# Pairwise dots: a load ring of three, a TensorE loop of six units, and stores issued by ScalarE

### What does this kernel compute?

```python
def reference(x):                       # x: (16384, 32, 128) fp32
    dot = jnp.einsum('bnd,bmd->bnm', x, x)
    iu, ju = jnp.triu_indices(32, k=1)
    return dot[:, iu, ju]               # (16384, 496)
```

### Which lines change?

The load ring has three buffers instead of four. The first load goes in four parts into the last buffer of the ring and is handled by TensorE outside its loop; the loop then has 21 turns of three loads (six units). ScalarE issues each store itself, behind a wait on its own copies; SyncE issues the loads alone.

```diff
@@ -34,11 +34,12 @@
 UNITS_PER_LOAD = 2
 LOADS = UNITS // UNITS_PER_LOAD
 LOAD_COLS = UNITS_PER_LOAD * UNIT_COLS
-LOAD_RING = 4
+LOAD_RING = 3
 PARTS = 4
 PART_COLS = LOAD_COLS // PARTS
 TILES_PER_PART = PART_COLS // TILE_COLS
 PE_TURN = LOAD_RING * UNITS_PER_LOAD
+PE_TURNS = (LOADS - 1) // LOAD_RING
 
 
 UNITS_PER_GROUP = 14
@@ -65,6 +66,7 @@
 
 
 
+        first_loaded = [sem(f"first_loaded{part}") for part in range(PARTS)]
         x_loaded = [sem(f"x_loaded{b}") for b in range(LOAD_RING)]
         later_loaded = [sem(f"later_loaded{part}") for part in range(1, PARTS)]
         dots_ready = sem("dots_ready")
@@ -80,14 +82,15 @@
 
         @block.tensor
         def _(pe):
-            def dots(b, unit, turn):
+
+            def dots(b, unit, before, wait_part):
                 slot = unit % SLOTS
 
-                pe.wait_ge(squares_turned, (turn * PE_TURN + b * UNITS_PER_LOAD + unit + 1) * MEMBERS)
+                pe.wait_ge(squares_turned, (before + unit + 1) * MEMBERS)
                 for t in range(TILES_PER_UNIT):
                     part, other = divmod(unit * TILES_PER_UNIT + t, TILES_PER_PART)
-                    if b == LOAD_RING - 1 and part > 0 and other == 0:
-                        pe.wait_ge(later_loaded[part - 1], turn * 16 + 16)
+                    if other == 0:
+                        wait_part(part)
                     for half in range(TILE_COLS // PAIR_COLS):
                         first = unit * UNIT_COLS + t * TILE_COLS + half * PAIR_COLS
                         cols = slice(first, first + PAIR_COLS)
@@ -95,11 +98,18 @@
                         done = nc.tensor.matmul(own, x[:, b, cols], x[:, b, cols], start=True, stop=True)
                 done.then_inc(dots_ready, 1)
 
-            with pe.Fori(0, LOADS // LOAD_RING) as turn:
+            for unit in range(UNITS_PER_LOAD):
+                dots(LOAD_RING - 1, unit, 0, lambda part: pe.wait_ge(first_loaded[part], 16))
+            with pe.Fori(0, PE_TURNS) as turn:
                 for b in range(LOAD_RING):
-                    pe.wait_ge(x_loaded[b], turn * 16 + 16)
+                    def wait_part(part):
+                        if part == 0:
+                            pe.wait_ge(x_loaded[b], turn * 16 + 16)
+                        elif b == LOAD_RING - 1:
+                            pe.wait_ge(later_loaded[part - 1], turn * 16 + 16)
+
                     for unit in range(UNITS_PER_LOAD):
-                        dots(b, unit, turn)
+                        dots(b, unit, turn * PE_TURN + UNITS_PER_LOAD + b * UNITS_PER_LOAD, wait_part)
 
         @block.vector
         def _(dve):
@@ -126,35 +136,42 @@
                         done = nc.scalar.copy(to, after[:, :, 0:RUN])
                     done.then_inc(pairs_packed, 1)
 
-            def pack_group(units, buffer):
+            def wait_packed(units):
+                act.wait_ge(pairs_packed, (units + 1) * MEMBERS)
+
+            def store_group(units, buffer, group_out):
                 for n in range(UNITS_PER_GROUP):
                     pack(units + n, lambda rows: packed[rows, buffer, n, :])
+                wait_packed(units + UNITS_PER_GROUP)
+                rows = packed[:, buffer, :, :].rearrange("p n c -> p (n c)")
+                act.dma_start(group_out, rows).then_inc(stored[buffer], 16)
 
             act.sem_inc(pairs_packed, MEMBERS)
+            for b in range(PACKS):
+                act.sem_inc(stored[b], 16)
             with act.Fori(0, GROUP_TURNS) as turn:
                 for buffer in range(PACKS):
                     act.wait_ge(stored[buffer], turn * 16 + 16)
-                    pack_group(turn * GROUP_TURN + buffer * UNITS_PER_GROUP, buffer)
+                    units = turn * GROUP_TURN + buffer * UNITS_PER_GROUP
+                    group_out = out[bass.ds(turn * PACKS + buffer, 1)].rearrange("g p c -> p (g c)")
+                    store_group(units, buffer, group_out)
             act.wait_ge(stored[0], GROUP_TURNS * 16 + 16)
-            pack_group(GROUP_TURNS * GROUP_TURN, 0)
+            store_group(GROUP_TURNS * GROUP_TURN, 0, out[GROUPS - 1])
             for n in range(LAST_UNITS):
                 pack(UNITS - LAST_UNITS + n, lambda rows: last[rows, n, :])
+            wait_packed(UNITS)
+            act.dma_start(last_out, last[:, :, :].rearrange("p n c -> p (n c)")).then_inc(last_stored, 16)
 
         @block.sync
         def _(sp):
-            def wait_packed(units):
-                sp.wait_ge(pairs_packed, (units + 1) * MEMBERS)
-
-            def store(group):
-                wait_packed((group + 1) * UNITS_PER_GROUP)
-                buffer = group % PACKS
-                sp.dma_start(out[group], packed[:, buffer, :, :].rearrange("p n c -> p (n c)")).then_inc(stored[buffer], 16)
-
-            for b in range(PACKS):
-                sp.sem_inc(stored[b], 16)
-            group = 0
-            for n in range(LOADS):
-                b = n % LOAD_RING
+            def load_parts(n, b, loaded):
+                for part in range(PARTS):
+                    cols = slice(part * PART_COLS, (part + 1) * PART_COLS)
+                    sp.dma_start(x[:, b, cols], x_dram[n, :, cols]).then_inc(loaded[part], 16)
+
+            load_parts(0, LOAD_RING - 1, first_loaded)
+            for n in range(1, LOADS):
+                b = (n - 1) % LOAD_RING
 
                 read = (n - LOAD_RING + 1) * UNITS_PER_LOAD
                 if read > 0:
@@ -165,17 +182,7 @@
                         for later in later_loaded:
                             sp.sem_inc(later, 16)
                 else:
-                    for part in range(PARTS):
-                        cols = slice(part * PART_COLS, (part + 1) * PART_COLS)
-                        loaded = later_loaded[part - 1] if part else x_loaded[b]
-                        sp.dma_start(x[:, b, cols], x_dram[n, :, cols]).then_inc(loaded, 16)
-
-                if read - UNITS_PER_LOAD >= (group + 1) * UNITS_PER_GROUP:
-                    store(group)
-                    group += 1
-            store(GROUPS - 1)
-            wait_packed(UNITS)
-            sp.dma_start(last_out, last[:, :, :].rearrange("p n c -> p (n c)")).then_inc(last_stored, 16)
+                    load_parts(n, b, [x_loaded[b]] + later_loaded)
             for b in range(PACKS):
                 sp.wait_ge(stored[b], (GROUPS + PACKS - 1 - b) // PACKS * 16 + 16)
             sp.wait_ge(last_stored, 16)
```

### What did one profiled run look like?

One profiled execution on the slowest core, in us unless ns is written; L12 is line 12 of the kernel. 1 busy time (PEld: TensorE's weight loads), 2 busy tenths in 40 slices (PEclk: granted clock), 3 DMA queues, 4 the chain that ended last, 5 costly groups with the idle time before them and its releaser, 6 DMA issues.

```text
span 859.2 us, 34639 instructions
## 1 busy us (share of the span) xinstructions
PE 564.2 (66%) x16384; PEld 548.9 (64%) x16384; DVE 304.7 (35%) x256; ACT 326.1 (38%) x516; POOL 0.2 (0%) x4
## 2 busy tenths in 40 slices
PE   3565766666578674867647667584776747765495
PEld 3554666666567674767647667584776747765495
DVE  0332433433234342433324424253332433433344
ACT  0432433424334333434333434254243433434344
POOL 0000000000000000000000000000000000000000
PEclk9997979979798798997979979798897988979898
DMA  9997999969989699787996999979897997979924
GB/s 390 433 423 326 391 368 391 371 248 388 384 352 368 274 396 429 310 359 286 409 420 262 391 380 375 368 307 384 368 384 306 366 407 328 383 285 404 412 115 192
DMA packets 11249, 303.56 MB, mean 353 GB/s; under 512 B 1232, under 2 KB 1232, under 8 KB 1360
## 3 DMA queue, kind: packets, MB, share of 16 engines
q1 hardware_dynamic: 11088, 300.95, 86.0%
HBM read 268.44 MB, written 32.51 MB: 350 GB/s over the span
## 4 chain that ended last, share of the span: by engine, by line
PE 66%; issue 29%; DVE 2%; DMA 1%; DVEq 0%; ACT 0%; ACTq 0%; SPq 0%
PE gram L95 66%; DVE turned L115 2%; DMA x<-x_cols 1%; DVEq L107 0%; ACT last L126 0%; DVEq L112 0%; ACTq L56 0%; SPq L154 0%
## 5 line engine op out<-in xcount | busy, mean ns | idle before, releaser
L95 PE MATMUL gram<-x 128*64 128x64 f32 x16384 | 564.2, 236 | 285.1 <-issue 268.2
L95 PEld LDWEIGHTS gram<-x 128*64 128x64 f32 x16384 | 548.9, 151 | 300.3 <-issue 296.2
L126 ACT COPY packed<-turned 32x496 f32<-32x496 f32 x504 | 316.0, 627 | 523.6 <-DVE turned L115 517.6
L115 DVE STREAM_TRANSPOSE turned<-gram 128x1024 f32<-128x1024 f32 x256 | 304.7, 1228 | 547.1 <-PE gram L95 538.2
L126 ACT COPY last<-turned 32x496 f32<-32x496 f32 x8 | 5.0, 627 | 2.4 <-DVE turned L115 2.3
L126 ACT ACT_TABLE_LOAD x4 | 5.1, 1283 | 1.1 <-SPq L154 1.0
L190 POOL MEMSET const-bfloat16-1.0<- 128x1 bf16 x1 | 0.1, 103 | 0.0
L190 POOL MEMSET const-uint8-127<- 128x1 uint8 x1 | 0.1, 103 | 0.0
L190 POOL MEMSET const-float32-1.0<- 128x1 f32 x1 | 0.1, 100 | 0.0
L190 POOL MEMSET const-float32-0.0<- 128x1 f32 x1 | 0.1, 99 | 0.2 <-issue 0.2
## 6 DMA issues: line engine op xcount, KB each, us to landing
x<-x_cols SPq DMA_DIRECT2D x63, 4096.0 KB, 15.1
dots<-packed SPq DMA_DIRECT2D x9, 3472.0 KB, 23.3
x<-x_cols SPq DMA_DIRECT2D x4, 1024.0 KB, 11.3
last_dots<-last SPq DMA_DIRECT2D x1, 496.0 KB, 5.4
```

Of the source, the lines that this page charges most:

```text
L95: done = nc.tensor.matmul(own, x[:, b, cols], x[:, b, cols], start=True, stop=True)
L115: nc.vector.transpose(rows, squares).then_inc(squares_turned, 1)
L126: done = nc.scalar.copy(to, after[:, :, 0:RUN])
```

### What were the times without the change?

| what | value |
|---|---|
| median of 3 runs | 856.39 us (856.38 to 861.53) |
| the profiled execution, its own time | 860.94 us |
| its span | 859.2 us |
| TensorE matmul busy | 564.2 us (66%) |
| VectorE busy | 304.7 us (35%) |
| ScalarE busy | 326.1 us (38%) |
| mean granted TensorE clock | 0.876 |
| share of 16 DMA engines, queue of loads and stores | 86.0%, 300.95 MB |
| share of 16 DMA engines, instruction queue | 1.3%, 158 packets, 2.59 MB |
| HBM read, written | 268.44 MB, 32.51 MB |
| chain that ended last | TensorE matmul 66%, issue 29% |
| last store, issue to landing | 5.4 us |

### Faster or slower?

Faster: a run takes 16.6% less time than it did.

The changed kernel takes 715.73 us (714.76 to 716.23, 4 runs), the kernel before 856.72 us in the same series (856.38 to 861.53, 4 runs). The ratio is 0.8341, 95% interval 0.8315 to 0.8367. The predicted 742 us was 26 us too high, and the time lies 0.27 us under the lower bound of the range, 716.

A forecast was written before the change was run, and what follows sets the result against it. Transfers were taken as the bound: loads 617 us plus stores 92 us give 709, with start 3 and end about 12, 724; the busy share gave 765. Predicted 742 us, 8 times in 10 between 716 and 800.

The forecast's parts named there:

- gaps of about 2.2 us after every 127 matmuls: TensorE, kernel before: stands 2.16 us after about 127 matmuls (254 instructions with weight loads), at borders of fetched 256-instruction blocks.
- a turn of six units would not be fetched anew: TensorE's loop: 1536 instructions and a few waits, six to seven blocks, likeliest stay on the chip and the gaps go.
- beside busy loads: Kernel before: each TensorE turn's ten packets are fetched beside busy loads; with that queue nearly idle, 803 matmuls ran without gap.
- The ring of three and ScalarE's stores: Load ring and store issue: priced near zero while transfers are the bound, as two loads stay queued.
- The strongest way to the slower side: TensorE's loop: six units fetched anew too, 21 returns to its head instead of 16, 885 us; slower by over 1%: 0.10.
- price for a return to the loop's head: TensorE's loop: a gap of 4 us and more and slow blocks behind it, about 6 us each.
- the step from 724 us to 742 us: Whole kernel: between sum 724 and busy-share figure 765, with some ring waits and a lower clock remaining, it took 742.
- the term for the stores: Transfers: one store took about 10 us in a stretch moving 6.4 MB, so 9.3 such stores are 92 us.
- start and end: Outside the transfers: a start of 3 us and an end of about 12 us (last part, transposes, copies, last store).
- second bound: DMA queues: the 0.873 busy share of the whole span before as the bound, 750 us and 15, so 765.
- waits of the ring and a lower clock: After the change: some waits of a ring of three and a lower clock remain; no separate size given.
- 268.4 MB of loads: Transfers: all loads at the 435 GB/s that loads alone moved, 617 us.

### Why was the prediction wrong in size and right in mechanism?

**The cause: TensorE's loop now stays on the chip.** Before, TensorE stood idle for 268.2 us in 107 waits with nothing in the profile to wait for: there it waited for its own program. After the change such waits come to 10.2 us in 6, and the transfers set the pace. The prediction read the gaps of about 2.2 us after every 127 matmuls as waits for blocks of TensorE's program, and held that a turn of six units would not be fetched anew. That is what happened. The packets on the instruction queue went from 158 to 8, all of them in the first 100 us, and the time from 856.72 to 715.73 us. With only the loop made longer in the changed kernel (18 units a turn) the fetches were 140 again and the time 819.43 us. With only a short loop (four units, loads of half the size) in the kernel before they were 4 and the time 715.04 us. So the loop's length alone is worth 104 us of the 141, and the whole gain appears with a short loop and half-size loads, without anything else of the change. That the loop explains the other 37 us too, through fewer returns to its head, is likely and not shown by itself.

The largest turn that still stays lies between six units, 1536 matmul and weight load instructions with their waits, and eight units, 2048 with theirs. The Trainium skill, "Runtime: NRT & Kernel Launch", section "Instruction fetch mechanics", puts TensorE's instruction memory at 128 KiB or 2048 instructions, filled in blocks of 16 KiB. The traces agree as far as they go: 158 packets of 2.59 MB are 16.4 KB each, a turn of 2048 instructions and its waits is fetched anew, and one of 1536 is not. The same section calls the cost of crossing a block's border "mostly hidden". That holds here where loads leave room (at the end of the kernel before 803 matmul instructions ran without a gap while six blocks came in, with the DMA engines 11% busy from 820 to 840 us) and not beside full loads, where the 107 waits were 2.5 us in the mean.

**A fetch was slow because the loads filled the DMA engines.** The prediction had the fetches "beside busy loads" and set the end of the kernel, where the loads' queue was nearly idle, against them. It held: with three quarters of nearly every load taken out of the kernel before, and the same 158 fetches, TensorE's idle time fell from 285 to 124 us and the time from 860.27 to 667.92 us. The remaining 32 us are shorter matmuls: their busy time fell from 564 to 532 us, with a mean granted clock of 0.917 where the kernel before had 0.876.

**The ring of three and ScalarE's stores, priced near zero.** For the stores this held: with ScalarE's stores alone put into the kernel before, the ratio of the times was 0.9967, 95% interval 0.9934 to 1.0001. The ring was not run alone. The short loop of four units, with a ring of four buffers of 2 MB and stores still issued by SyncE, reached 715.04 us, the changed kernel 715.73 us, so neither is needed for the gain.

**The strongest way to the slower side, that six units are fetched anew as well (885 us), did not come about.** Its price for a return to the loop's head, about 6 us, was more than the runs give: the changed kernel with a loop of 18 units makes 9 returns fewer than the kernel before and took 39 us less than its 858.52 us, 4.3 us for each, with whatever the ring and the split first load give counted in.

**What failed: the step from 724 us to 742 us, and the term for the stores.** The terms of transfers, start and end summed to 724 us. The prediction then took the DMA engines' busy share of the span before (87.3%, 750 us) as a second bound, which gave 765 us with start and end, left room for waits of the ring and a lower clock, and settled at 742. That is 18 of the 26 us; most of the rest is the store term below.

The busy share is no measure of the work. In the kernel before 303.56 MB in 750 us are 405 GB/s of busy time, while after the change 301.10 MB took 98.5% of 713.9 us, 703 us or 428 GB/s. The engines counted as busy in stretches in which they moved less. Why a half-empty queue moves less in its busy time is not shown.

For the waits and the clock there was no room in the time, as the transfers set the pace: the queues stood at 98.5%, and TensorE, at a mean granted clock of 0.904 between its levels of 1.2 and 2.4 GHz, was busy for 541.3 us of 713.9 and idle for 151.2 us until load data came.

**The terms of the sum.**

| term | predicted | measured |
|---|---|---|
| 268.4 MB of loads | 617 us (435 GB/s) | 623 us, worked out from 431 GB/s in full stretches |
| the large stores | 92 us | 72 us, by leaving them out |
| start and end | 15 us | 19 us, what is left of the 642.0 us span without the large stores |
| sum | 724 us | 714 us, the span |

The store term was mis-sized by 20 us. It came from a stretch of the kernel before in which 16.6 us of busy time moved 6.4 MB (384 GB/s) with a store among loads, and the slowness there was put down to the store. Stretches of the kernel before without any store were slow as well; this one, from 360 to 380 us, moved 358 GB/s at a DMA share of 0.88, so 407 GB/s of busy time:

```profile
360.00:380.00 20.00, 14.45 (x438) 14.17 (x439) 7.30 (x7) 7.62 (x13) 0.00 (x0) 0.91 0.88 358
```

After the change, stretches with a store run at 430 GB/s like all others.

Start and end were 15 us in the sum and are 19 us as a remainder. The chain of the kernel after shows what the end is made of. Its last wait for a load ends here:

```profile
690.42 0.14 issue
690.55 15.16 PE gram L98 x512
```

The matmuls (15.2 us), the last transposes, the copies and the last store (3.7 us) fill the remaining 23.5 us of the span. The last of the load data and the last large store move in this time too, so it is not a term to be added to the transfers as it stands.

The three terms together were 10 us too high (724 against the 714 us of the span). The second bound pushed the forecast further the same way, and a range whose lower end was 716 under a sum of 724 left only 8 us for errors of the terms. The sum of 724 was the closer forecast, but it came so close partly by luck: the stores were priced 20 us too high, the loads, start and end 10 us too low.

### What carries over to other kernels?

Gaps on an engine that wait for nothing in the profile and recur after a fixed number of instructions (here about 127 matmul records), with about as many packets on the instruction queue in every turn, were here the sign of a loop too long to stay on the chip. Shorten the turn until the count stops growing (here eight units to six, or four), or leave the DMA engines room: full loads are what made the waits for fetches 2.5 us long in the mean.

When a change makes transfers the bound, take the rate from a full stretch of the trace and apply it to all bytes, stores too. The busy share of a kernel that another engine held up overstated here the time that the transfers needed (750 us against 703).

### What did the runs show of the hardware?

- A loop of 1536 matmul and weight load instructions on TensorE was fetched once (8 packets in all, none after 100 us), loops of 2048 and 4608 anew in every turn (158 and 140 packets).
- Stores and loads cost the same per byte in this mix: 32.0 MB of stores on a queue of their own added 71.9 us (445 GB/s) to loads that ran at 431 GB/s. With the stores on the loads' own queue, a kernel with the same bytes took as long (715.04 us against 715.73).
- A return to the head of a loop that is fetched anew left TensorE idle for 3.9 to 5.6 us even with light DMA traffic (DMA share 0.45 from 100 to 600 us), where many borders within a turn cost 0.3 us or nothing; others, in the 20 us after a store was issued, still cost 1.8 to 3.7 us.
- A ring of 8 MB in four buffers kept the DMA engines as full as one of 12 MB in three: 99.3% of the span and 715.04 us, against 98.4% and 715.73 us.
